# Set-up without a barrier, the last tile's grids on VectorE, mask 7 moved from ScalarE to VectorE, and a new order of steps

**Profiler page.** How to read it: one execution, slowest core, us unless ns; L and a number is a source line. 1 busy time by engine, 2 the same in 40 slices (tenths; PEclk the granted TensorE clock), 3 DMA queues, 4 the chain that set the end, 5 groups by cost and what they waited for, 6 DMA issues and landing times.

```text
span 920.2 us, 15190 instructions
## 1 busy us (share of the span) xinstructions
PE 722.2 (78%) x4406; PEld 566.0 (62%) x4406; DVE 642.0 (70%) x2713; ACT 532.3 (58%) x1340; POOL 530.2 (58%) x298
## 2 busy tenths in 40 slices
PE   7664787887888798888898788888878887876737
PEld 5642465666666576667676576666666666664626
DVE  2314256468786979778767887787879787978375
ACT  1023434576757585757567684857585758564533
POOL 0014321666858494849385867758494949483335
PEclk9757757599989999988889999998999899987868
DMA  8000000000000000000000000000000000000000
GB/s 225 8 0 0 1 1 1 1 8 1 4 1 4 1 2 1 5 10 4 1 4 1 4 1 1 4 2 4 1 4 2 3 1 4 2 3 1 4 1 6
DMA packets 5395, 7.67 MB, mean 8 GB/s; under 512 B 929, under 2 KB 4258, under 8 KB 5122
## 3 DMA queue, kind: packets, MB, share of 16 engines
q10 hardware_dynamic: 1472, 3.64, 1.4%
q1 hardware_dynamic: 3842, 3.07, 1.3%
HBM read 5.66 MB, written 1.05 MB: 7 GB/s over the span
## 4 chain that ended last, share of the span: by engine, by line
POOL 48%; issue 31%; PE 8%; DVE 6%; ACT 2%; POOLq 0%; DVEq 0%; ACTq 0%
POOL sums L656 22%; POOL prod L627 9%; POOL prod L640 8%; POOL prob_even L614 3%; POOL rs_d L590 2%; DVE wexp L1577 1%; PE ps L1016 1%; PE ps L1001 1%; POOL rs_b L590 1%; POOL b_sc L590 1%; PE ps L1032 1%; POOL rs_a L590 1%; ACT prob_even L737 1%; PE ps L1188 1%; PE ps L1141 1%
## 5 line engine op out<-in xcount | busy, mean ns | idle before, releaser
L656 POOL TENSOR_TENSOR sums<-sim 128x1024 f32<-128x1024 f32 x128 | 254.3, 2004 | 26.0 <-DVE floor L1553 14.6
L1141 PE MATMUL ps<-ident,wexp 128*128 128x128 f32 x1024 | 152.3, 300 | 10.1 <-DVE wexp L1577 10.1
L1141 PEld LDWEIGHTS ps<-ident,wexp 128*128 128x128 f32 x1024 | 134.1, 157 | 22.8 <-issue 11.7
L1577 DVE SCALAR_TENSOR_TENSOR wexp<-sums,floor 128x1024 f32<-128x1024 f32 x80 | 132.9, 1665 | 1.7 <-POOL sums L656 1.7
L754 ACT ACTIVATE prob_t<-ps 128x512 f32<-128x512 f32 x144 | 76.5, 531 | 63.1 <-PE ps L1016 62.5
L640 POOL TENSOR_TENSOR prod<-att,qkv 128x1024 f32<-128x1024 f32 x32 | 92.7, 2917 | 25.7 <-ACT att L781 25.7
L627 POOL TENSOR_TENSOR prod<-qkv 128x1024 f32<-128x1024 f32 x32 | 88.1, 2771 | 16.4 <-DVE qkv L1347 16.4
L590 POOL TENSOR_TENSOR rs_c<-var_c,half 128x1 f32<-128x1 f32 x16 | 8.8, 549 | 148.3 <-DVE var_c L1292 148.3
L1035 PE MATMUL ps<-VC,prob_t 128*128 128x72 f32 (+1 forms) x640 | 81.8, 286 | 10.6 <-ACT prob_t L754 10.3
L1301 DVE TENSOR_REDUCE nmax<-ps 128x6 f32<-128x924 f32 x48 | 53.5, 1116 | 52.4 <-PE ps L999 32.9
L1016 PE MATMUL ps<-ident,prob_even 128*128 128x128 f32 x320 | 57.3, 297 | 39.3 <-POOL prob_even L614 12.6
(11 more groups left out here) (224 smaller groups left out, 1637.0 us busy)
## 6 DMA issues: line engine op xcount, KB each, us to landing
xs<-in_x ACTq DMA_DIRECT2D x1, 1024.0 KB, 10.8
out_x<-xs SPq DMA_DIRECT2D x16, 64.0 KB, 1.5
cbuf<-in_ctx_t SPq DMA_DIRECT2D x4, 153.8 KB, 2.2
we<-in_f_we ACTq DMA_DIRECT2D x1, 512.0 KB, 14.2
pk_wq<-in_pk_wq SPq DMA_DIRECT2D x1, 512.0 KB, 12.2
down<-in_pk_down ACTq DMA_DIRECT2D x1, 512.0 KB, 14.8
up<-in_pk_up ACTq DMA_DIRECT2D x1, 512.0 KB, 15.5
row_sb<-in_rows SPq DMA_DIRECT2D x1, 326.0 KB
```

Source lines behind the costliest of these rows:

```text
L656: pool.tensor_tensor(sums[:, h % NSUM, :, :], sim[:, h, :].unsqueeze(2).to_broadcast([P, KEYS, KEYS]), sim[:, PH + h, :].unsqueeze(1).to_b ...
L1141: mm = pe.matmul(ps[:, WBANK + c // 4, (c % 4) * P:(c % 4 + 1) * P], wexp[:, h % NEXP, c * P:(c + 1) * P], ident[:, :], is_transpose=True, ...
L1577: dve.scalar_tensor_tensor(out=wexp[:, h % NEXP, :], in0=e, scalar=floor[:, h:h + 1], in1=e, op0=ALU.is_ge, op1=ALU.mult).then_inc(done(f" ...
```

**Starting point.**

| what | value |
|---|---|
| median of 3 runs | 924.19 us (922.65 to 927.83) |
| the profiled execution: time, span | 921.91 us, 920.2 us |
| mean granted clock of TensorE | 0.883 of full speed |
| busy share of PE, DVE, ACT, POOL | 78%, 70%, 58%, 58% |
| chain that ended last, largest shares | POOL 48%, issue 31%, PE 8%, DVE 6% |
| POOL sums L656 | 254.3 us busy, 128 instructions |
| DVE wexp L1577 | 132.9 us busy, 80 instructions |
| ACT wexp L853 and L856 | 55.7 + 55.2 us busy, 48 instructions each |

**Task.**

```python
x = x + tanh(g_xattn[0]) * L0_xattn(layernorm(x), ctx)          # 8 heads of 64, context of 154
x = x + tanh(g_ffn[0])   * L0_ffn(layernorm(x), ...)            # 16 x 16 attention inside each token, then 8 gated experts
x = x + tanh(g_xattn[1]) * L1_xattn(layernorm(x), ctx, mask)    # 16 heads of 8
x = x + tanh(g_ffn[1])   * L1_ffn(layernorm(x), ...)            # product keys:
#   sim = q . keys (2 sides, 8 heads, 32 keys); top 16 of each side; top 16 of the sums;
#   out = sum over the chosen experts of gelu(xn . down) * softmax(scores) * up
```

**Modification.** The set-up's block goes. Each engine runs the set-up's instructions at the head of its own list, and steps of the tiles wait for the folded weights by semaphore where they first need them. The set-up's scratch tensors lie inside `wexp`. The first tile of x has a DMA of its own, and tile 0's steps up to the softmax of unit 0 (`first=True`) stand between the set-up's instructions; the folds of VC and wc come after tile 0's unit 0 and after its qkv. `ON_ACT` loses head 7, whose mask VectorE makes in one instruction. The last tile's eight grids are made on VectorE (`last_grid`), each ahead of its mask. All engines' lists of steps are in another order, as shown for GpSimd and VectorE; those of ScalarE and TensorE also begin at another step, so that the same step carries another number of bodies. The orders in which steps share PSUM banks follow.

```diff
@@ set-up of the kernel before: a block of its own, left out here @@
-        with ExitStack() as tmp:
-            def scratch(name, shape, dt=F32):
-                return tmp.enter_context(nc.sbuf_tensor(name, shape, dt))
-
-            row_sb = scratch("row_sb", [P, ROW_TOTAL])
-
...
-            block = tmp.enter_context(nc.Block())
-
-            @block.sync
...
-        ON_ACT = (1, 4, 7, )
+        ON_ACT = (1, 4, )
...
+        scratch_at = [0]
...
+            v = wexp[0:parts, :, :].rearrange("p n g -> p (n g)")[:, a:a + n]
...
+        row_sb = scratch(P, ROW_TOTAL)
...
+            sp.dma_start(xs[:, 0:1, :], d_x[:, 0:1, :]).then_inc(x0_in, 16)
...
-                if not there(t):
+                if not there(t) or t == TILES - 1:
...
-            pool.wait_ge(half_set, 1)
-
             def body(i):
-                d_sums(7, i - 5)
                 norm(0, i - 2)
+                rsqrt_var("a", i - 1)
                 rsqrt_var("c", i - 3)
-                rsqrt_var("a", i)
                 rsqrt_var("b", i - 2)
                 d_sums(0, i - 4)
                 d_sums(1, i - 4)
+                d_sums(2, i - 4)
                 b_qk(0, i - 2)
+                d_sums(3, i - 4)
                 b_qk(1, i - 2)
-                d_sums(2, i - 4)
-                d_sums(3, i - 4)
                 d_sums(4, i - 4)
                 b_av(0, i - 2)
                 b_av(1, i - 2)
                 d_sums(5, i - 4)
+                d_sums(6, i - 4)
                 rsqrt_var("d", i - 3)
-                d_sums(6, i - 4)
+                d_sums(7, i - 4)
                 b_pow3(i - 2)
...
+            rsqrt_var("a", 0, first=True)
+            norm(0, 0, first=True)
...
+                if t == TILES - 1:
+                    act.wait_ge(LAST.sem, LAST.after(f"l{h}", 0))
+                else:
+                    wait(act, f"d_s{h}", t)
...
+            act.activation(tg[:, 2:4], row("gf"), ACT.Tanh).then_inc(A("tanh"), 1)
+            normed("a", 0, first=True)
+            act.wait_ge(A.sem, A.after("tanh", 0))
+            act.wait_ge(T.sem, T.after("kv", 0))
+            act.activation(vt1[:, :], ps[:, 3, 2 * CTX:3 * CTX], ACT.Copy, scale=tg[:, 1:2]).then_inc(A("vt1"), 1)
+            turned("a", 0, first=True)
+            act.wait_ge(T.sem, T.after("g0", 0))
+            act.activation(G[:, 0, 0:6 * CTX].rearrange("p (k n) -> p k n", k=2), ps[:, 0:2, 0:3 * CTX], ACT.Copy)
+            act.activation(G[:, 0, 6 * CTX:FLAT], ps[:, 2, 0:2 * CTX], ACT.Copy).then_inc(A("g0"), 1)
+            act.wait_ge(T.sem, T.after("cw", 0))
+            act.activation(cw[:, :], ps[0:CD, 5:7, :].rearrange("p k n -> p (k n)"), ACT.Copy,
+                           scale=tg[0:CD, 0:1]).then_inc(A("cw"), 1)
+            exps(0, 0, first=True)
...
+                if u == 0 and t == 0:
+                    pe.wait_ge(V.sem, V.after("v_blk", 0))
+                    pe.wait_ge(V.sem, V.after("vw0", 0))
+                    for g, bank_ in enumerate([5, 6, 4]):
+                        mm = ctx_turn(pe, g, bank_)
+                    mm.then_inc(T("vc"), 1)
...
+                if t == 0:
+                    wait(pe, "b_qkv", 0)
+                    pe.wait_ge(keys_in, 16 * 2)
+                    for n in range(2 * PH):
+                        mm = pe.matmul(ps[:, 3, n * KEYS:(n + 1) * KEYS], pk_wq[:, n, :], pk_keys[:, n, :],
+                                       start=True, stop=True)
+                    mm.then_inc(T("wc"), 1)
...
+            ctx_keys(pe, 0).then_inc(T("k"), 1)
+            pe.wait_ge(I.sem, I.after("eye", 0))
+            pe.wait_ge(wt1, 16 * 3)
+            pe.matmul(ps[:, 4, 0:P], wqt1[:, :], ident[:, :], start=True, stop=True).then_inc(T("wq1"), 1)
+            pe.wait_ge(V.sem, V.after("wk", 0))
+            ctx_small(pe, 0, 3).then_inc(T("kv"), 1)
+            turn("a", 0, first=True)
+            pe.wait_ge(wt0, 16 * 3)
+            pe.wait_ge(A.sem, A.after("kt0", 0))
+            ctx_scores(pe).then_inc(T("g0"), 1)
+            for h in range(UNIT):
+                mm = pe.matmul(ps[0:CD, 5 + h // 4, (h % 4) * D:(h % 4 + 1) * D], wvt0[:, h, :], wout0[:, h, :],
+                               start=True, stop=True)
+            mm.then_inc(T("cw"), 1)
+            pe.wait_ge(A.sem, A.after("g0", 0))
+            scores(0, 0, first=True)
+            wait(pe, "a_axt", 0)
+            pe.wait_ge(fold_in, 16 * 3)
+            pe.matmul(ps[:, 7, 0:2 * D], f_wdt[:, :], f_wup[:, :], start=True, stop=True)
+            pe.matmul(ps[:, 7, 2 * D:4 * D], f_bd[:, :], f_wup[:, :], start=True, stop=True).then_inc(T("wdu"), 1)
+            pe.wait_ge(A.sem, A.after("cw", 0))
+            pe.wait_ge(V.sem, V.after("wq1", 0))
+            for g, bank_ in enumerate([5, 6, 4]):
+                mm = ctx_values(pe, g, bank_)
+            mm.then_inc(T("vw0"), 1)
...
+            def last_grid(h, t):
+
+                if h == 0:
+                    wait(dve, "d_exz", t)
+                if h >= NSUM:
+                    wait(dve, f"d_m{h - NSUM}", t)
+                else:
+                    wait(dve, f"d_m{h + (PH - 1 - h) // NSUM * NSUM}", t - 1)
+                dve.tensor_tensor(sums[:, h % NSUM, :, :],
+                                  sim[:, h, :].unsqueeze(2).to_broadcast([P, KEYS, KEYS]),
+                                  sim[:, PH + h, :].unsqueeze(1).to_broadcast([P, KEYS, KEYS]), ALU.mult)\
+                    .then_inc(LAST(f"l{h}"), 1)
+
             def d_mask(h, t):
 
                 if not there(t):
                     return
-                wait(dve, f"d_s{h}", t)
+                if t == TILES - 1:
+                    last_grid(h, t)
+                    dve.wait_ge(LAST.sem, LAST.after(f"l{h}", 0))
+                else:
+                    wait(dve, f"d_s{h}", t)
                 wait(dve, "d_flr", t)
                 wait(dve, f"d_w{h - NEXP}" if h >= NEXP else f"d_w{h + (PH - 1 - h) // NEXP * NEXP}", t if h >= NEXP else t - 1)
                 e = sums[:, h % NSUM, :, :].rearrange("p a b -> p (a b)")
                 dve.scalar_tensor_tensor(out=wexp[:, h % NEXP, :], in0=e, scalar=floor[:, h:h + 1], in1=e,
                                          op0=ALU.is_ge, op1=ALU.mult).then_inc(done(f"d_m{h}"), 1)
+                while t == TILES - 1 and h + 1 in ON_ACT:
+                    h += 1
+                    last_grid(h, t)
...
             def body(i):
-                unit_max(2, i - 4)
-                b_sum_qk(0, i - 3)
                 b_sum_qk(1, i - 3)
-                unit_on(1, i - 4)
-                moments("a", i)
                 b_largest(i - 3)
                 d_fin(i - 6)
                 b_shift(i - 3)
                 d_mask(2, i - 5)
-                mean_var("a", i)
+                unit_max(0, i - 2)
                 b_sum(i - 3)
-                unit_max(0, i - 2)
-                d_mask(3, i - 5)
+                moments("a", i)
                 b_sum_av(0, i - 3)
+                b_sum_inv(i - 3)
                 unit_on(2, i - 4)
+                unit_rec(i - 2)
                 b_sum_av(1, i - 3)
-                b_sum_inv(i - 3)
                 c_res(i - 4)
                 moments("d", i - 4)
+                var_eps("a", i - 1)
                 mean_var("d", i - 4)
+                var_eps("d", i - 4)
                 b_norm(i - 3)
-                unit_rec(i - 2)
-                var_eps("d", i - 4)
-                d_mask(5, i - 5)
-                ctx_vb(i - 4)
                 neg_mean("d", i - 4)
+                d_mask(3, i - 5)
                 b_x2(i - 3)
                 b_mean_square(i - 3)
+                ctx_kb(i - 4)
                 b_logits(i - 3)
-                b_ratio(i - 3)
                 d_top(0, i - 4)
                 d_most(i - 4)
+                b_ratio(i - 3)
                 d_top(1, i - 4)
+                d_mask(5, i - 5)
+                d_top(2, i - 4)
                 d_shift(0, i - 4)
-                d_top(2, i - 4)
-                var_eps("a", i)
                 d_shift(1, i - 4)
                 d_mask(6, i - 5)
+                d_cands(i - 4)
                 b_res(i - 3)
                 moments("c", i - 3)
-                d_cands(i - 4)
                 mean_var("c", i - 3)
                 var_eps("c", i - 3)
                 d_ctop(0, i - 4)
                 neg_mean("c", i - 3)
+                d_ctop(1, i - 4)
                 unit_res(i - 2)
-                d_ctop(1, i - 4)
+                d_ctop(2, i - 4)
                 moments("b", i - 2)
-                d_ctop(2, i - 4)
-                ctx_kb(i - 4)
+                d_zsum(i - 4)
                 mean_var("b", i - 2)
-                d_zsum(i - 4)
+                d_mask(7, i - 5)
+                d_zinv(i - 4)
                 var_eps("b", i - 2)
-                d_zinv(i - 4)
                 d_over(i - 4)
                 neg_mean("b", i - 2)
+                neg_mean("a", i - 1)
                 unit_max(1, i - 3)
                 d_floor(i - 4)
```

(200 more changed lines are left out.)

431 lines of the change are left out of this document (154 added, 277 removed), and 25 rows, old and new, of tables (LINES, SHARED).

**Forecast.** Three stretches were taken to set the end: set-up with tile 0, steady bodies ruled by the order of steps in a loop through all engines, and the last tile's grids. 924 - 17 - 6 - 2 = 899 us, 80% range 880 to 914.

**After the run.** Slower: a run takes 2.2% more time than it did.

The changed kernel takes 945.2 us (median of 4 runs, 935.55 to 948.21) against 923.4 us before: ratio 1.022, interval 1.0126 to 1.0314, slower by about 22 us.

A forecast was written before the change was run, and what follows sets the result against it.

The forecast's parts named there:

- the set-up: Start through tile 0: tile 0's values end near 46 us, 21 us earlier, less the folds' cost; 17 us off.
- the steady tiles: Bodies between tile 0 and tile 15: order of steps rules the 48.6 us period; 0.4 us a tile off, 6 us.
- the last tile: Last tile's grids and masks: eight grids and six masks on VectorE take 18.0 us, so 2 us go.
- The prediction's rival: Steady bodies: VectorE's extra mask lengthens the period by 1.6 us, 24 us over 15 tiles, giving 929 us; slower 0.07.
- the 2 to 6 us: Tile 0: estimated cost of the folds of VC and wc coming back inside it, against the 21 us gained.
- The mechanism: Set-up: only unit 0's scores (4.49 us) precede L167 on TensorE, ending near 36 us; the softmax hides under it.

**Why the prediction was wrong.**

The prediction was 899 us, from 17 us off the set-up, 6 us off the steady tiles and 2 us off the last tile. The change measured 945.2 us against 923.4 us, 22 us slower.

**The failed step is the steady tiles.** The prediction said that the order of steps rules the period and took 0.4 us a tile off, without any row for the new order. The period went from 48.6 to 50.3 us in the profiled executions, 26 us more over 15 tiles.

**The main cause is the new order of steps, with mask 7 on VectorE.** With the old order and mask 7 on ScalarE, and set-up and last tile as changed, the kernel took 916.3 us, 29 us less than 945.2. How the order takes the time is shown in part: filling TensorE's waits gave 16.6 us, mask 7 back on ScalarE 14.1 us, and both together 23.6 us (921.6 us).

**One part is TensorE's clock.** In nearly every tile of the new order TensorE has several waits within about 5 us, for block c's values and for VectorE's normalisation of block b's values (the latter up to 2.24 us), and its granted clock falls there from 2.4 to 1.2 GHz for 3.4 to 17.1 us. The mean granted clock from 200 to 850 us is 0.89 against 0.94. The steps behind these waits lie on the loop that runs once for each tile. Filling the waits with 17 products that nobody reads, and nothing else, brought the clock to 0.96 and the time from 945.2 to 928.6 us. The Trainium skill, "TensorE: Matmul & The Clock Gate", section "HAM oscillation — how this bites in real kernels", describes a loop whose wait throttles TensorE anew at every step; the trace agrees that the clock falls again in 10 of 12 tiles, though here TensorE waits for other engines and not for a DMA. The filled waits raise the clock above that of the kernel before, and they were not tried there, so 16.6 us is what the clock gives back and not what the change took by it. An estimate of the latter goes by proportion: the filled waits took away some 91 us at half clock of the stretch from 200 to 850 us (0.89 to 0.96), and the old order has 52 us less of it than the new one (0.93), worth some 9 or 10 of the 29 us.

**What makes the clock fall more often is open.** The normalisation's one instruction takes 1.66 us instead of 0.27 us, since GpSimd now makes grid 6 beside it. The Trainium skill, "SBUF — State Buffer", section "Who interferes with whom", says that a VectorE instruction with two SBUF inputs contends with a GpSimd instruction that reads SBUF; the trace agrees, 0.29 us against 1.66 us with that grid moved away. But with the grid moved away the kernel still took 939.4 us at a granted clock of 0.91, although TensorE's wait for the normalised values was gone and its wait there for ScalarE's gelu was near that of the kernel before (9.7 us in all against 8.2). And in five of ten tiles the clock had fallen before that wait began. So it is one contributor at most.

**Mask 7.** The prediction's rival named VectorE's extra mask as the way to 929 us, by lengthening the period by 1.6 us and so eating 19 us gained at both ends. The period did grow by 1.7 us, but mask 7 makes up only part of it: back on ScalarE alone it gave 14.1 us (931.1 us), 0.9 us a tile in the profiled executions. Moved to another place on VectorE it gave nothing (950.0 us), but that place lay on the loop too. With TensorE's waits filled its return gave 7 us, within the intervals (921.6 against 928.6 us), at the same granted clock of 0.96. How much of its cost is its own and how much goes by the clock isn't settled.

**The set-up.** The values of tile 0's first unit were said to end near 46 us, 21 us earlier; they ended at 47.97 us instead of 67.57. But only 12.6 us were left at the first grid, where 17 were forecast, and that in the fastest execution: in the run with TensorE's waits filled, which is the same up to there, the first grid came 5.7 us earlier than before, at half clock from 133 to 149 us where the fastest execution had full clock. So 6 us is nearer to what the set-up gives in the new order. The products for the key weights now stand in tile 0's own path (6.24 us on the chain of waits, from 53.19 us), so more than the 2 to 6 us came back behind it. The mechanism was right, its size was off.

**The last tile.** Eight grids and six masks on VectorE were summed as if back to back, 18.0 us against 20.0 us. The instructions are as fast as said (1.22 and 1.28 us), but from the first grid's start to the last mask's end it took 22.4 us. VectorE's list holds tile 14's last addition between them; it waits for TensorE's 3.80 us of products, and VectorE makes no grid meanwhile, where GpSimd did before. Set-up and last tile together, in the old order, gained 7 us, where 19 were forecast.

**What to carry to other kernels.**

In a loop through several engines, look in each body for the places where TensorE waits and what its granted clock does right behind them: the steps behind several short waits can run at half clock (5.74 us a tile here, against 4.58 with the waits filled), and filling the waits tells what the clock is worth. Such a repair must also be tried in the kernel before, to tell what the change took by it; here it was not. Where the loop has several paths of nearly one length, shortening one stage of it shows in that stage and not in the time, so a sum of stage differences from one trace is no cause until a run has taken that stage away. A profile of one execution can be luckier than the median in a stage of its own, as the set-up here. Work that moves to an engine whose list is taken in order inherits that list's waits.

**What the runs showed of the hardware that was not expected.**

Products that nobody reads made a kernel faster: 17 in each body, 560 instead of 541 us of TensorE's time from 200 to 850 us, and 16.6 us less in all. VectorE's small multiplication (128 x 128, both inputs in SBUF) took 0.27 us alone and 1.66 us beside one of GpSimd's grids of 1.9 us, ending 0.15 us behind it. The same instructions of the set-up took 149.09 us to the first grid in one execution and 155.97 us in another, with a granted clock of 1.00 and 0.50 from 133 to 149 us.
